# A recommender tower in three-pass fp32 matmuls: the second weight chunk of the OR stage moved ahead of a conversion and a relu

## What was changed

On ScalarE, the high part of weight chunk OR+1 now comes before the last conversion of field 5 and the relu of AND's last tile, and no longer after both. On VectorE, its low part now comes before the last partial sum of AND and the last conversion's low part. Nothing is added or taken away, and no wait is changed.

```diff
@@ ScalarE
-            for j in range(HALVES):
+            for j in range(HALVES - 1):
                 convert_hi(5, j, places[1])
+            weight_hi(OR + 1)
+            convert_hi(5, HALVES - 1, places[1])
             and_second(KT - 1)
-            weight_hi(OR + 1)
             and_hi(KT - 1)
@@ VectorE
             convert_lo(4, HALVES - 1, places[0])
             for j in range(HALVES - 1):
                 convert_lo(5, j, places[1])
+            weight_lo(OR + 1)
             add_partial(2 * KT - 1)
             convert_lo(5, HALVES - 1, places[1])
-            weight_lo(OR + 1)
             add_pairs(KT - 1)
             and_lo(KT - 1)
```

## The computation

```python
x_not = jnp.take(field_vectors, not_idx, axis=1)
t = jnp.tanh(jax.nn.relu(x_not @ Wn1 + bn1) @ Wn2 + bn2)
iv = field_vectors.at[:, not_idx, :].set(t)

def pair_fuse(pairs, W1, b1, W2, b2):
    v = jnp.concatenate([jnp.take(iv, pairs[:, 0], axis=1), jnp.take(iv, pairs[:, 1], axis=1)], axis=-1)
    return jax.nn.relu(v @ W1 + b1) @ W2 + b2
and_out = pair_fuse(and_pairs, Wa1, ba1, Wa2, ba2)
or_out = pair_fuse(or_pairs, Wo1, bo1, Wo2, bo2)
...
sum_res = and_out.sum(axis=1) + or_out.sum(axis=1) + jnp.einsum('bfh,f->bh', iv, remaining)
return sum_res / count
...
h = jnp.concatenate([z, dense_ctx], axis=1)
h = jnp.maximum(h @ W_top1 + b_top1, 0.0)
h = jnp.maximum(h @ W_top2 + b_top2, 0.0)
y = h @ W_top3
```

## Where the time went without the edit

| | |
|---|---|
| time, median of 3 runs | 586.74 us (586.45 to 587.25) |
| the profiled execution's own time | 586.56 us |
| its span in the trace | 584.6 us |
| TensorE matmul (PE) busy | 570.6 us, 98% of the span |
| VectorE (DVE) busy | 269.8 us, 46% |
| ScalarE (ACT) busy | 175.1 us, 30% |
| GpSimd (POOL) busy | 158.8 us, 27% |
| chain that ended last | PE 92%, DVE 3%, issue 1%, ACT 1%, DMA 1% |
| granted TensorE clock, mean | 0.989 |

### Profiler output for the unedited kernel

One profiled execution on the slowest core, in us unless ns is written; L12 is line 12 of the kernel. 1 busy time (PEld: TensorE's weight loads), 2 busy tenths in 40 slices (PEclk: granted clock), 3 DMA queues, 4 the chain that ended last, 5 costly groups with the idle time before them and its releaser, 6 DMA issues.

```text
span 584.6 us, 6309 instructions
## 1 busy us (share of the span) xinstructions
PE 570.6 (98%) x2540; PEld 473.0 (81%) x2540; DVE 269.8 (46%) x308; ACT 175.1 (30%) x226; POOL 158.8 (27%) x158
## 2 busy tenths in 40 slices
PE   5999999999999999999999999899999999999997
PEld 5888888888888888888888888688888888888885
DVE  7532222322333231302763467878677534764521
ACT  2443223213234312113613223623323421122133
POOL 4660000073174037272027144003343600000000
PEclk8899999999999999999999999989999999999998
DMA  6841211211242121242224211133368763223210
GB/s 200 297 124 37 70 39 36 67 43 37 77 122 90 41 69 36 81 131 82 67 64 135 91 36 38 35 108 109 91 193 268 205 158 108 97 84 109 100 43 1
DMA packets 21724, 55.82 MB, mean 95 GB/s; under 512 B 8032, under 2 KB 8160, under 8 KB 21696
## 3 DMA queue, kind: packets, MB, share of 16 engines
q1 hardware_dynamic: 10224, 36.29, 18.7%
q0 software_dynamic: 11136, 18.91, 11.3%
q10 hardware_dynamic: 336, 0.23, 0.2%
HBM read 70.06 MB, written 0.00 MB: 120 GB/s over the span
## 4 chain that ended last, share of the span: by engine, by line
PE 92%; DVE 3%; issue 1%; ACT 1%; DMA 1%; ACTq 0%; POOL 0%; DVEq 0%; POOLq 0%
PE gemm L753 30%; PE gemm L755 30%; PE gemm L754 30%; DMA rows<-tables,not_index 1%; DVE rest_rows L633 1%; DVE x L560 1%; PE gemm L809 1%; DVE w_lo L533 0%; PE gemm L798 0%; DMA head_i<-head 0%; ACT x L338 0%; ACT w_hi L314 0%; DVE gemm L611 0%; PE gemm L901 0%; DVE x L567 0%
## 5 line engine op out<-in xcount | busy, mean ns | idle before, releaser
L753 PE MATMUL gemm<-x,w_hi 128*128 128x512 f32 x552 | 215.9, 391 | 3.3 <-DVE w_lo L533 2.8
L755 PE MATMUL gemm<-x,w_lo 128*128 128x512 f32 x552 | 215.5, 390 | 0.0
L754 PE MATMUL gemm<-x,w_hi 128*128 128x512 f32 x552 | 215.4, 390 | 0.0
L533 DVE TENSOR_TENSOR w_lo<-w_raw,w_hi 128x1024 fp32r<-128x1024 f32 x69 | 84.4, 1225 | 192.3 <-ACT w_hi L314 191.9
L270 POOL DMA_INDIRECT rows<-tables,pair_index x96 | 104.7, 1090 | 201.4 <-DVE sources L550 172.8
L753 PEld LDWEIGHTS gemm<-x,w_hi 128*128 128x128 f32 x552 | 104.0, 188 | 25.7 <-DVE w_lo L533 3.2
L754 PEld LDWEIGHTS gemm<-x,w_hi 128*128 128x128 f32 x552 | 104.0, 188 | 21.6
L755 PEld LDWEIGHTS gemm<-x,w_lo 128*128 128x128 f32 x552 | 103.9, 188 | 21.6
L314 ACT ACTIVATE w_hi<-w_raw 128x1024 fp32r<-128x1024 f32 x69 | 72.9, 1057 | 143.6 <-PE gemm L753 135.2
L753 PE MATMUL gemm<-hid,w_hi 128*128 128x512 f32 x256 | 99.6, 389 | 0.0
L754 PE MATMUL gemm<-hid,w_hi 128*128 128x512 f32 x256 | 99.6, 389 | 0.0
(11 more groups left out here) (83 smaller groups left out, 225.5 us busy)
## 6 DMA issues: line engine op xcount, KB each, us to landing
w_raw<-weights SPq DMA_DIRECT2D x69, 512.0 KB, 3.3
rows<-rest_rows POOLq DMA_DIRECT2D x16, 128.0 KB, 5.8
rows<-tables,pair_index POOLq DMA_INDIRECT x96, 2.8
rows<-tables,rest_index POOLq DMA_INDIRECT x32, 2.4
head_i<-head SPq DMA_DIRECT2D x1, 103.5 KB, 2.1
sources<-dense_t ACTq DMA_DIRECT2D x3, 32.0 KB, 1.9
sources<-w_dense ACTq DMA_DIRECT2D x3, 32.0 KB, 2.1
rows<-tables,not_index POOLq DMA_INDIRECT x4, 5.2
```

What stands on the lines that cost most here:

```text
L533: nc.vector.tensor_tensor(w_lo[:, c % 2, :], w_raw[:, c % 2, :], w_hi[:, c % 2, :].bitcast(F32), ALU.subtract).then_inc(w_ready, 1)
L753: first = nc.tensor.matmul(bank(g), wh, moving[:, 0, k, :], start=start, stop=False)
L754: nc.tensor.matmul(bank(g), wh, moving[:, 1, k, :], start=False, stop=False)
L755: return first, nc.tensor.matmul(bank(g), wl, moving[:, 0, k, :], start=False, stop=stop)
```

## Timing with the edit

Run time went down by 0.58%.

| | before | after |
|---|---|---|
| time, median of 7 executions | 586.53 us (25 more, beside the experiments: 586.52) | 582.61 us |
| profiled execution, time and span | 586.56 and 584.6 us | 582.61 and 580.7 us |
| ratio to before, 95% interval | | 0.9942 (0.9925 to 0.9958) |

The changed kernel is faster by 3.9 us between the medians; the ratio says 3.4 us, with an interval of 2.5 to 4.4 us. The two differ because 2 of the 7 executions of the kernel before took only 584.6 and 584.7 us, which the median does not see. So did 5 of the 25 beside the experiments: 583.8 to 584.8 us, at a mean granted clock of 0.992, where the others took 585.8 to 587.7 us at 0.986 to 0.991. The spans of the two profiled executions differ by 3.9 us.

What follows compares the result with a forecast made beforehand. TensorE, busy 98% of the span, was taken to bound the kernel. 2.39 us of wait plus 1.74 us of slow clock made 4.1 us saved, giving 582.6 us, between 581.9 and 584.4.

Steps and rivals of the forecast that it cites:

- the wait: TensorE ahead of OR+1: VectorE starts the low part at 376.04 us, not 378.43, so OR+1 begins 2.39 us earlier.
- the slow clock behind it: OR+1's 24 matmuls on TensorE: 7.18 us against about 5.44 at full clock, so 1.74 us come back if it holds.
- The short wait that is left keeps the clock: TensorE ahead of OR+1: some 0.4 us idle left keeps the clock; if it falls, gain 2.4 us, time 584.3.
- The chunk behind: OR+2's low part: ready near 382.6 us, wanted at 382.76, small wait possible; over 2 us late, about 586.7 us total.

## Looking back

### Why the prediction was right

The forecast was 582.6 us (581.9 to 584.4) from 586.74; the measured time is 582.61 us. Its two terms, the wait and the slow clock behind it, are what the traces show. That the point is met to 0.01 us is luck: the forecast took 4.13 us off 586.74, the medians moved by 3.92 us from 586.53, and the two differences of 0.21 us cancel.

**The main cause.** Ahead of the second weight chunk of the OR stage, TensorE stood idle for 2.76 us until VectorE had made the low part of the weights, and then ran 24 matmuls at a lowered clock. The change starts that low part earlier, and the distance from the last matmul of the first chunk to the first of the second goes from 3.14 to 0.75 us (2.39 us), and the 24 matmuls from 7.18 to 5.57 us (1.61 us). The sum, 4.00 us, is the difference of the two spans (584.6 and 580.7 us) up to 0.1 us; what else differs between the two traces, 0.46 us more ahead of this place and 0.36 us less behind it, nearly cancels.

**The wait, by counting operations ahead of the weights.** The forecast took 2.39 us: on VectorE the low part starts where the partial sum had started. It measured 2.39 us. ScalarE's half does not do it without VectorE's. With ScalarE's order changed alone, VectorE still did the partial sum and the conversion first, TensorE still stood idle for 2.11 us, the clock still fell (0.54), and the kernel took 585.45 us. With both, but VectorE's partial sum still ahead of the weights, TensorE was idle for 0.95 us and the kernel took 582.92 us, against 582.61 for the whole change; the trace shows the 0.6 us of the sum, the times do not settle it. VectorE's half alone wasn't tried. By the order of the lists in the kernel's text it could not run: its low part would wait for a high part that ScalarE makes only behind a relu which waits for VectorE's later partial sum, so neither would ever go on.

**The clock, as a second price of the same wait.** The forecast was 1.74 us, from 7.18 us against 5.44 us for a chunk at full clock. By the traces it is 1.61 us, so this term was 0.13 us too large: the chunk behind a short wait takes 5.57 us, as its first matmuls start a little further apart (0.33 us from the first to the second). That the idle time is the cause, and not the work of the other engines beside these matmuls, is shown by a run in which 12 additional matmuls filled the wait: the weights came as late as before (3.13 us behind the last matmul of the first chunk), but in the trace the clock stayed at 1.00 and the 24 matmuls took 5.58 us. The median was 584.78 us against 586.52, which the spread of the executions leaves unsettled. The two levels of the clock are seen in the distances of the matmuls: 0.43 us apart behind the long wait and 0.23 us otherwise. The Trainium skill, "TensorE: Matmul & The Clock Gate", section "Wait — 56ns, not 53.3ns?", gives 426.7 ns from start to start at 1.2 GHz for 512 columns, and by that the trace agrees; for 2.4 GHz it gives 215.7 ns, where this trace has 227 ns (24 matmuls in 5.44 us), and the trace decides here.

**The short wait that is left keeps the clock.** The forecast had this as the likelier case, with 584.3 us if not. Behind 0.35 us of idling the granted clock is 1.00 in the trace, and in another behind 0.95 us too.

**The chunk behind.** The forecast feared that the moved operations would make the third weight chunk late, as the work was only put behind the second. Its low part ends at 382.91 us and TensorE begins the chunk at 383.35: 0.44 us to spare, where the forecast had 0.16 (382.6 against 382.76). The relu behind the moved partial sum waits 1.62 us on ScalarE, and nothing on TensorE waits for it.

**What stays open.** In 5 of 25 executions the kernel before took 583.8 to 584.8 us at a mean granted clock of 0.992, near the 584.2 to 585.8 us of the run with the filled wait. It would fit if the clock did not fall in these in spite of the wait, but there is no trace of such an execution. If so, the gain in them is only that of the wait. Another cause is not ruled out: times also spread by about 1 us where the trace shows no long wait ahead of this chunk. With the filled wait, 4 of 10 executions took 585.5 to 585.8 us at a mean clock of 0.988 to 0.990 and the others 584.2 to 584.9 at 0.992 to 0.995; the changed kernel took 583.69 us once and 582.5 to 582.9 otherwise.

### What to carry to other kernels

In an engine that works a list in strict order, look at each stage's first waits for what stands ahead of the operand that the bottleneck wants next, and sort the list by when each result is needed: here operations of 0.69 and 1.22 us on VectorE stood ahead of weights that TensorE waited for, and once they stood behind, nothing on TensorE waited for them. Where a producer runs on two engines, look at both lists: here moving it on ScalarE alone took only 0.65 us off a wait of 2.76 us. Price a wait of TensorE by the gap and, where the granted clock falls behind it, by the slow matmuls too: here 2.39 us of waiting saved brought 1.61 us more.

### What the runs showed of the hardware

In one trace the granted clock is lowered (0.54) behind a wait of 2.11 us, in a stream that was busy without a break for over 300 us: most of the next nine matmuls of 512 columns start 0.43 us apart, and then they are 0.23 us apart again. In the traces with waits of 0.35 and 0.95 us at the same place it stays full. Whether it falls behind the long wait in every execution, no run shows. In the trace of the filled wait, 12 matmuls whose results are never used kept it full: their 2.88 us of work lay in the wait, the next chunk began no later, and it took 1.60 us less.
